# Other numbers of identity transposes on TensorE: eight for four in two early places, and seventeen new ones before the output products

**Profiler page.** One profiled execution on the slowest core, in us unless ns is written; L12 is line 12 of the kernel. 1 busy time (PEld: TensorE's weight loads), 2 busy tenths in 40 slices (PEclk: granted clock), 3 DMA queues, 4 the chain that ended last, 5 costly groups with the idle time before them and its releaser, 6 DMA issues.

```text
span 108.3 us, 1428 instructions; the slowest of 8 cores (106.5 to 108.3 us)
## 1 busy us (share of the span) xinstructions
PE 97.4 (90%) x330; PEld 51.4 (48%) x330; DVE 91.0 (84%) x233; ACT 80.6 (74%) x143; POOL 47.2 (44%) x65
## 2 busy tenths in 40 slices
PE   3998999989999999999979999969999999966930
PEld 3997554635455545564444444234444444413610
DVE  0194998999979999996856999999969997999581
ACT  3032882899998889999765999839999999846400
POOL 3229241885928869986000059003980097000000
PEclk9999999999999999999999999999999999997595
DMA  2989998992000000000000000000000000032004
GB/s 32 239 229 342 273 307 163 342 313 72 3 0 0 0 3 0 0 0 0 3 6 0 0 0 0 0 0 0 0 0 0 0 0 0 0 105 92 0 33 160
DMA packets 6791, 7.36 MB, mean 68 GB/s; under 512 B 816, under 2 KB 5632, under 8 KB 6784
## 3 DMA queue, kind: packets, MB, share of 16 engines
q1 hardware_dynamic: 6608, 7.24, 23.0%
q10 hardware_dynamic: 176, 0.04, 0.4%
HBM read 6.76 MB, written 0.52 MB: 67 GB/s over the span
## 4 chain that ended last, share of the span: by engine, by line
PE 70%; DVE 12%; issue 9%; ACT 5%; POOL 1%; DVEq 0%; POOLq 0%
PE ps L1230 43%; PE ps L1192 7%; PE ps L1224 6%; PE ps L1312 4%; PE ps L1263 3%; DVE cand L970 2%; PE ps L1277 2%; DVE h L1050 1%; PE ps L1290 1%; PE ps L1197 1%; PE ps L1283 1%; DVE hidden L960 1%; ACT L781 1%; ACT h L620 1%; DVE den L1039 1%
## 5 line engine op out<-in xcount | busy, mean ns | idle before, releaser
L1230 PE MATMUL ps<-mixed,w_kvr 128*128 128x512 f32 x72 | 33.2, 595 | 0.0
L1230 PE MATMUL ps<-x_all,w_kvr 128*128 128x512 f32 x64 | 28.6, 594 | 0.0
L1230 PEld LDWEIGHTS ps<-x_all,w_kvr 128*128 128x128 f32 x64 | 12.0, 190 | 14.7 <-issue 14.2
L1230 PEld LDWEIGHTS ps<-mixed,w_kvr 128*128 128x128 f32 x72 | 12.7, 190 | 11.8 <-issue 11.3
L823 DVE BATCH_NORM_STATS2 stats<-x_all 128x6 f32<-128x256 f32 x32 | 11.8, 411 | 4.9 <-DMA x_all<-x 4.9
L498 POOL TENSOR_SCALAR xn_stage<-x_all,neg_mean,rstd 128x256 f32<-128x256 f32 x24 | 13.0, 556 | 5.4 <-issue 2.8
L910 DVE CUSTOM_DVE_ANT_0 weight<-ps,far 128x512 f32<-128x512 f32 x14 | 9.6, 688 | 3.1 <-PE ps L1230 2.9
L892 DVE SCALAR_TENSOR_TENSOR mixed<-ps,vecs,weight 128x512 f32<-128x512 f32 x14 | 10.2, 746 | 0.9 <-PE ps L1230 0.9
L1004 DVE SCALAR_TENSOR_TENSOR weight<-ps,weight 128x512 f32<-128x512 f32 x14 | 9.2, 688 | 1.6 <-PE ps L1230 1.6
L590 ACT ACTIVATE prev_v<-ps,one_minus 128x512 f32<-128x512 f32 x14 | 9.7, 695 | 0.7 <-PE ps L1224 0.7
L1224 PEld LDWEIGHTS ps<-ident,xn_stage 128*128 128x128 f32 x56 | 6.8, 141 | 7.0 <-issue 6.5
(11 more groups left out here) (147 smaller groups left out, 168.0 us busy)
## 6 DMA issues: line engine op xcount, KB each, us to landing
x_all<-x SPq DMA_DIRECT2D x7, 512.0 KB, 11.0
x_all<-x SPq DMA_DIRECT2D x2, 256.0 KB, 4.1
x_all<-x_own_t SPq DMA_DIRECT2D x1, 512.0 KB, 3.7
w_c<-cn_w SPq DMA_DIRECT2D x1, 256.0 KB, 5.1
w_kvr<-wk_t SPq DMA_DIRECT2D x1, 256.0 KB, 7.9
w_kvr<-wv_t SPq DMA_DIRECT2D x1, 256.0 KB, 8.3
r_tanh<-distance_in SPq DMA_DIRECT2D x1, 256.0 KB, 8.0
w_kvr<-wr_t SPq DMA_DIRECT2D x1, 256.0 KB, 5.7
```

Source lines behind the costliest of these rows:

```text
L1230: last = mm(ps[:, pair + m, :], w[:, k, m * P:(m + 1) * P], src[:, k, :], start=(k == 0), stop=(k == M - 1))
```

**Timings so far.**

| what | value |
|---|---|
| median of three executions | 110.84 us (110.66 to 110.88) |
| the profiled execution's own time | 110.61 us |
| its span, slowest core (core 6) | 108.3 us |
| spans of cores 0 to 7 | 106.6, 108.3, 108.2, 107.8, 107.6, 106.5, 108.3, 107.8 us |
| mean granted clock of cores 0 to 7 | 0.988, 0.984, 0.984, 0.984, 0.995, 0.988, 0.973, 0.996 |
| PE, DVE, ACT, POOL busy on core 6 | 90%, 84%, 74%, 44% |
| core 6, granted clock 0 to 96 us / 98 to 100 / 100 to 102 / 102 to 104 | 1.00 / 0.73 / 0.50 / 0.92 |
| core 6, start of the product behind the four turns of 14.70 us | 15.14 us |

**Reference program.**

```python
xn = layernorm(x)                          # x: 1 x 4096 x 256
k, v, r = (mix(xn) @ W.T for W in (Wk, Wv, Wr))
s = (sigmoid(r) * wkv(k, v)) @ Wo.T        # a scan over all 4096 tokens
gf = global_net(xn.mean(axis=1))
out = xn
for _ in range(3):                         # the coupling cycles
    h = gelu(out @ w1 + b1)
    h = gelu(h @ w2 + b2)
    h = gelu(h @ w3 + b3)
    tf = sigmoid(h @ w4 + b4)
    coupling = 0.1 + adaptive_range * (0.7 * gf + 0.3 * tf - 0.5) * 2
    out = out + coupling * twist(out)
y = x + s * silu(out)
```

**Modification.** The two `light` calls in front of `layer1(0, 1)` and `turned_layer1(0)` issue eight turns each and not four. Three calls are new: two turns ahead of `layer3(2)`, six between `layer3(2)` and `logits(2)`, and nine between `logits(2)` and the first output product. Nothing else is changed (one blank line is added).

```diff
             layer1(0, 0)
-            light(4, NET_BANK + 1)
+            light(8, NET_BANK + 1)
             layer1(0, 1)
             pe.wait_ge(s_own, 1)
             pe.wait_ge(s_xown[0], 1)
-            light(4, TURNED_PAIR + 0)
+            light(8, TURNED_PAIR + 0)
             turned_layer1(0)
...
             project_r(1)
+            light(2, NET_BANK + 1)
             layer3(2)
+            light(6, NET_BANK)
             pe.wait_ge(s_g2, 3)
             pe.wait_ge(s_g3, 3)
             logits(2)
+            light(9, OUT_BANKS[0])
             out_product(0, 0, 0, TN, OUT_BANKS[0])
```

**Predicted.** TensorE was taken to set the early pace and the slowest core the time: core 6 -0.39 us, core 7 +0.70 us, slowest span about +0.2 us, half taken. Forecast 110.95 us, range 110.4 to 111.5 us.

**After the run.** Change in run time: -0.55%.

| | before | changed |
|---|---|---|
| median | 110.84 us | 110.19 us (109.99 to 110.31) |
| longest span in the profiled execution | 108.3 us (core 6) | 108.1 us (core 4) |
| spans of cores 0 to 7 | 106.6, 108.3, 108.2, 107.8, 107.6, 106.5, 108.3, 107.8 | 107.7, 107.9, 107.7, 106.9, 108.1, 107.4, 107.8, 107.7 |

The changed kernel takes 0.9945 of the time before (95% interval 0.9929 to 0.9961), 0.65 us less.

The account below looks back on a forecast made before the run.

Parts of the forecast that it names:

- If the late turns hold the clock, cores that lost it (core 6) gain.: Core 6's first gating multiply, behind the output products, would start at 101.85 us, not 102.94 us, 1.09 us earlier.
- Core 7, whose clock never fell, becomes the slowest at 108.5 us and sets the time.: End of the spans: core 7 gets +0.70 us, from 107.8 to 108.5 us; the slowest span grows about 0.2 us.
- Its own figure for a core that lost its clock: Core 6's whole span: +0.48 + 0.22 - 1.09 = -0.39 us, from 108.3 to 107.9 us.
- Eight more early turns leave 0.48 us on the path.: Early layer1 calls: eight turns cost 0.88 us, the GpSimd wait at 23.89 us takes up 0.40 us, 0.48 us is left.
- The two turns ahead of layer3 cost 0.22 us, the nine fit nearly into their wait.: Two turns delay tanh, coupling and SiLU 0.22 us on every core; nine ahead of output products nearly fit 1.07 us waiting.
- Nothing else swallows the early delay.: After the GpSimd wait, the chain runs through TensorE to about 57.7 us, then VectorE and TensorE; nothing swallows the 0.48 us.
- The prediction's other branch: Later GpSimd or VectorE waits swallow the early 0.48 us: core 7 ends at 108.0, core 6 at 107.4, kernel about 110.5 us.

Follow-up runs that it names:

- the twenty further executions: Twenty further executions of the unchanged kernel before, taken with the follow-up experiments; median 110.73 us.

**Why the prediction was wrong.**

The prediction was 110.95 us with a range of 110.4 to 111.5 us; the kernel took 110.19 us. The main cause of the gain is that TensorE keeps 2.4 GHz through the output products on the cores that used to lose it. On those the first gating multiply came 92.19 us after the first product of layer1 before, since it waited for half-speed output products (5.38 us); it now comes 91.68 us after it, behind products of 3.61 us, although the extra turns delay the SiLU by 0.58 us (from 90.44 to 91.02 us after layer1). With the seventeen late turns taken out and the early ones left in, five of eight cores fell to half clock and the kernel took 111.04 us; with the late ones alone it took 109.98 us and none fell. With the early ones and only the nine turns ahead of the output products it took 109.96 us, and none fell either.

- *If the late turns hold the clock, cores that lost it (core 6) gain.* This was right. The gain in it was put at 1.09 us of the wait before the gating multiply, and that is the distance between the kept and the fallen core (92.19 - 91.10 = 1.09 us).
- *Core 7, whose clock never fell, becomes the slowest at 108.5 us and sets the time.* This step failed, and it decided the sign. It took one execution's spread for a property of the cores. The clock fell on four of eight cores there, and its latest-starting core, core 7 (layer1 at 11.30 us), happened to be spared. Over 18 executions before, the slowest core had a mean clock of 0.972 to 0.974 in 17, which no core has whose trace shows the clock kept through the output products, and 0.984 in one, and never the 0.996 of core 7. So the time before was set by a late core that had also lost its clock, and such a core gains. The median of those longest spans was 108.6 us, not the 108.3 us of the profiled one; the five of the changed kernel have 108.2 us. The prediction knew that late cores might lose clock in other executions and allowed 0.1 us for it; it decided the sign. Its own figure for a core that lost its clock, -0.39 us, would have given about 110.45 us. The Trainium skill, TensorE: Matmul & The Clock Gate, section "What's actually happening", says that the default is the slow clock, that recent activity lifts it, and that the monitor runs free of the kernel's start. The trace agrees as far as it goes: the same program fell on cores 1, 2, 3 and 6 and not on 0, 4, 5 and 7 in one execution, and cores 3 and 0 had begun layer1 at 10.09 and 10.06 us, with the same work from there on.
- *Eight more early turns leave 0.48 us on the path.* Mis-sized: layer3 came 84.98 us after layer1 and not 84.49 us, and 0.21 us of that is the two turns ahead of it, so 0.28 us is left. With the early turns put back to four the gating multiply came 0.25 us earlier. The wait for GpSimd behind the early products, which took up the rest, was 0.56 us and not the 0.40 us that its row names. On core 6 before, the product ahead of it began at 21.61 us, and the next turns of such a product begin 1.72 us later, at 23.33 us; they began at 23.89 us, 0.56 us later. The row counts idle time from a modelled end at 23.49 us.
- *The two turns ahead of layer3 cost 0.22 us, the nine fit nearly into their wait.* Right: 0.21 us for the two; the nine start the output products 0.19 us later (88.05 us after layer1 with them, 87.86 us without), but the multiply waits for the SiLU and came at 91.68 and 91.69 us. A term was missing: the six turns between layer3 and logits were put at nothing, and they push logits and the SiLU 0.08 to 0.09 us further.
- *Nothing else swallows the early delay.* Right: the product behind the turns that waited for GpSimd comes 24.99 - 11.10 = 13.89 us after layer1, and came 24.35 - 10.75 = 13.60 us after it before, and the 0.29 us is still there at layer3.

With these the sum holds. A late core that lost its clock before ended about 97.55 us after the start of layer1 and now ends 97.0 us after it, 0.55 us less; 0.65 us was measured against the first median before and 0.54 us against that of the twenty further executions. The prediction's other branch, 110.5 us if later waits took up the early cost, was nearer the time, but by luck: no later wait took it up.

**What to carry to other kernels.**

A fall of the clock that is seen on some cores of one execution may well be found on the slowest core of most executions, since the time is a maximum over the cores (here in at least 17 of 18): compare the mean clock of the slowest core over many executions before taking the spared cores as the ones that set the time. Here filling one of two short waits ahead of the last products was enough, and each further group of turns placed on the path only cost (0.25 us early, 0.30 us around layer3, read from the traces; the kernels' times differ by no more than their intervals). To size a wait on TensorE, take starts of equal groups and subtract their usual distance, not the idle time that counts from a modelled end.

**What the runs showed of the hardware that was not expected.**

Two waits of 0.67 and 1.07 us, with 0.7 us of small products between them, were enough for the clock to fall from 2.4 to 1.2 GHz on 4 of 8 cores before, and on 5 of 8 with only the early turns. With either wait filled by turns of the identity, no core of 8 fell, although waits of 0.77 us or 0.67 us stayed (where the first was filled, two more turns stood ahead of layer3). On eight of these nine cores the fall came only after the waits: on core 6 the clock was still 1.00 up to 98 us and 0.50 from 100 to 102 us, when TensorE was fully busy again. On the ninth, core 3 before, it came at the very end of the second wait (0.91 from 97.00 to 97.66 us, when its output products start, and 0.50 behind).

Identity turns count as work for the clock. The Trainium skill, TensorE: Matmul & The Clock Gate, section "Part 4: PE-mode transpose", says that transposes do not count as busy in the same way and do not bring the full clock. Here nine transposes as the only filling kept 1.00 on all eight cores and 109.96 us, where the same kernel without them fell on five cores and took 111.04 us, so for holding the clock the measurement decides against that sentence for these turns, which the kernel issues as `nc.tensor.transpose` and the trace lists as MATMUL. Whether transposes alone would raise a fallen clock is not shown by these runs.
